# Scans of a recurrent layer moved from VectorE's projection stage into the first eight groups of the gate stage

**Profiler page.** The page is one execution under the profiler, slowest core; times in us unless marked ns, Lnnn a source line. Parts: engine busy times, 40 slices in busy tenths (PEclk is TensorE's granted clock), DMA queues, the critical chain, the costliest instruction groups (busy, mean ns, idle before and its releaser), DMA issues.

```text
span 1263.7 us, 22814 instructions; the slowest of 8 cores (1258.4 to 1263.7 us)
## 1 busy us (share of the span) xinstructions
PE 1183.4 (94%) x7712; PEld 765.7 (61%) x7760; DVE 647.4 (51%) x857; ACT 349.6 (28%) x661; POOL 635.5 (50%) x558
## 2 busy tenths in 40 slices
PE   4799799899989999899998999989999899989998
PEld 2345344687448854488446884468744786448843
DVE  3453633666256651766427664366625665176620
ACT  3133032232322322333222323223232232223301
POOL 1440118564385625766076651856428562576624
PEclk9899999899998999899998999989999899989999
DMA  8789921896229942499315981188622894219701
GB/s 226 204 273 246 315 78 50 240 260 185 51 76 264 261 123 62 136 259 258 77 56 183 257 245 34 50 236 259 189 51 61 268 254 135 67 67 242 226 2 66
DMA packets 82321, 208.35 MB, mean 165 GB/s; under 512 B 35872, under 2 KB 35872, under 8 KB 81440
## 3 DMA queue, kind: packets, MB, share of 16 engines
q1 hardware_dynamic: 42336, 156.78, 43.3%
q0 software_dynamic: 9440, 42.73, 10.4%
q10 hardware_dynamic: 30432, 7.39, 3.1%
HBM read 177.78 MB, written 26.21 MB: 161 GB/s over the span
## 4 chain that ended last, share of the span: by engine, by line
PE 86%; DMA 5%; DVE 4%; DVEq 3%; issue 1%; ACT 1%; POOL 0%; SPq 0%; ACTq 0%; POOLq 0%
PE pb L288 39%; PE pb L349 26%; PE pb L329 9%; PE pb L240 8%; PE pb L268 4%; DVEq L571 3%; DVE guT L561 2%; DMA boutb<-bout 2%; DMA wbuf<-wgu_t 2%; DMA xbuf<-xe 1%; DVE u L620 0%; DVE pu L617 0%; ACT guT L422 0%; POOL wbuf L772 0%; SPq L717 0%
## 5 line engine op out<-in xcount | busy, mean ns | idle before, releaser
L349 PE MATMUL pb<-wdfull,hbT 128*128 128x512 bf16 x1504 | 331.1, 379 | 1.7
L288 PE MATMUL pb<-tsum,wbuf 128*128 128x256 f16 x2688 | 327.1, 276 | 0.0
L288 PE MATMUL pb<-xnbT,wbuf 128*128 128x256 f16 x2016 | 258.6, 279 | 39.0 <-DVE u L620 38.7
L288 PEld LDWEIGHTS pb<-tsum,wbuf 128*128 128x128 f16 x2688 | 265.9, 99 | 33.9
L349 PEld LDWEIGHTS pb<-wdfull,hbT 128*128 128x128 bf16 x1536 | 150.4, 98 | 181.1
L288 PEld LDWEIGHTS pb<-xnbT,wbuf 128*128 128x128 f16 x2016 | 200.9, 100 | 69.9 <-issue 41.2
L561 DVE TENSOR_TENSOR_SCAN guT<-lam_sb,carry,guT 128x512 bf16<-128x512 f32 x64 | 141.2, 2271 | 148.5 <-ACT guT L422 148.5
L803 POOL TENSOR_TENSOR c<-c,s_sb 128x512 bf16<-128x512 bf16 x64 | 83.6, 1306 | 253.7 <-ACT c L477 247.8
L777 POOL TENSOR_TENSOR wbuf<-wbuf 128x1024 f16<-128x1024 f16 x84 | 178.6, 2126 | 17.0 <-DMA wbuf<-wgu_t 13.0
L441 ACT ACTIVATE silu<-c 128x256 bf16<-128x256 f32 x252 | 104.4, 414 | 176.8 <-DVE c L635 90.8
L785 POOL TENSOR_TENSOR hbT<-c,silu 128x256 bf16<-128x256 f32 x84 | 56.4, 671 | 187.9 <-ACT silu L441 187.9
(11 more groups left out here) (69 smaller groups left out, 840.6 us busy)
## 6 DMA issues: line engine op xcount, KB each, us to landing
wbuf<-sums SPq DMA_DIRECT2D x84, 768.0 KB, 6.0
wbuf<-wgu_t SPq DMA_DIRECT2D x84, 512.0 KB, 5.5
wbuf<-wgu_t SPq DMA_DIRECT2D x96, 256.0 KB, 6.1
out<-xbuf POOLq DMA_DIRECT2D x31, 512.0 KB, 3.0
xbuf<-xe POOLq DMA_DIRECT2D x7, 2048.0 KB, 10.7
wbuf<-wgu_t SPq DMA_DIRECT2D x12, 768.0 KB, 8.5
sums<-wbuf SPq DMA_DIRECT2D x12, 768.0 KB, 7.3
wdfull<-wd_t POOLq DMA_DIRECT2D x4, 1536.0 KB, 12.4
```

What stands on the lines that cost most here:

```text
L288: ins = eng.matmul(bank[:, half * 256:half * 256 + 256], w[:, half * 512 + kc * 128:half * 512 + kc * 128 + 128], rhs(kc), start=(first an ...
L349: ins = eng.matmul(pb[b][:, 0:512], hbT[:, c * T + m * 128:c * T + m * 128 + 128], wdfull[:, c * D + n * 512:c * D + n * 512 + 512], start ...
```

**Starting point.**

| What | Value |
|---|---|
| Time, median of 3 runs (lowest to highest) | 1267.97 us (1266.38 to 1268.16) |
| The profiled execution: its time, span of its slowest core | 1265.33 us, 1263.7 us |
| TensorE busy | 1183.4 us (94%) |
| VectorE, ScalarE, GpSimd busy | 647.4 (51%), 349.6 (28%), 635.5 us (50%) |
| Mean granted TensorE clock, all cores | 0.974 to 0.978 of full speed |
| TensorE waiting at L288 for `u4` (VectorE, L620) | 38.7 us in 7 waits, longest 6.3 us |
| Scans, 128x512, 64 of them: min, median, max | 1.250, 2.106, 4.785 us |

**Task.**

```python
xn = layernorm(x)
u = xn @ W_in.T + b_in
h[t] = exp(lambda_log) * h[t-1] + gamma * u[t]      # scan along the sequence, per channel
s = h @ W_out.T + b_out + xn
gate, up = xn @ wg.T, xn @ wu.T                     # 1024 -> 3072, weights int * 1/127
g = silu((silu(gate) * up) @ wd.T)                  # 3072 -> 1024
out = x + s * g
```

**Change tried.** VectorE no longer runs the eight scans of tiles 2 to 8 ahead of the first group. Scan `g` now follows the six operations of group `g`, for the groups 0 to 7, and the carry is saved after group 8. No other engine's program is changed.

```diff
         for k in range(1, NT + 1):
-            if k >= 2:
-                for ec in range(NK):
-                    scan(k, ec)
-                save_carry(k)
             for g in range(NG):
                 if k >= 2:
                     group(k, g)
+                    if g < NK:
+                        scan(k, g)
+                    if g == NK:
+                        save_carry(k)
                     continue
```

**Outcome.** About level: a run takes 0.27% less time than it did.

The kernel became a little faster: 1265.95 us against 1269.51 us (medians of 20 runs each), a ratio of 0.9973 (95% interval 0.9962 to 0.9984), where 1335 us had been forecast.

A forecast was written before the change was run, and what follows sets the result against it. TensorE was taken to set the pace in the gate stage of tiles 2 to 8. 1268 - 54 + 125 gave about 1338 us, put at 1335 since part of the scan may slip in; range 1262 to 1370.

The forecast's parts named there:

- The gain: Head of the gate stage, tiles 2 to 8: removing TensorE's wait and the low clock after it saves about 54 us.
- The clock term: In the 5 us after each head wait the grant is 0.55 with TensorE busy, 2.25 us lost per tile, seven tiles.
- what a scan costs a group: Gate stage: scan ends near 395.4, adds 2.3 us late, each of 56 groups stretches: 129 us, 125 net of slack.
- some 4 us of slack: Gate stage: slack taken off the 129 us of stretched groups, counted once per tile.
- The prediction's own rival: Gate-stage scans take their 2.1 us median, groups stretch 0.3 us, 17 us in all, about 1231 us; faster given 0.14.
- the sign: Whole kernel: slower at 0.82, faster at 0.14, within 0.2% at 0.04.
- a scan of 3.74 us: Scan from 360.1 to 363.8 us, ending 1.1 us after a GpSimd product begun behind it and not lengthened.

**Why the prediction was wrong.**

**The main cause.** The wait for eight scans at the head of the gate stage was removed, but most of the gain went into two new losses. Per core and over seven tiles, the gate stages took 570.0 us before. With GpSimd's fourth sum and the load of x both cut down, the changed kernel's stages took 514.3 us: 56 us were to be had. With only the load of x cut they took 557.4 us: the scans, held up by the fourth sum, cost 43 us. With nothing cut they took 553.3 to 570.1 us: the 2 MB of x, landing while TensorE wants weights, cost 3 us on average and 12 us on the slowest core (570.1 against 558.5 us). The time is the slowest core's, and its ratio is 0.9973. That it hardly moved is a coincidence of sizes: 56 us won, 43 and 12 lost. The two prices hang together: with only the fourth sum cut, the undisturbed cores' stages took 526.7 us on average, so that where the scans no longer slow TensorE the load of x costs some 12 us on the average core too.

**The gain was forecast rightly.** 38.7 us of waiting and 7 x 2.25 us of low clock were put at 54 us; the two cuts together show 56. The clock term is real: where TensorE stood for 5 us, its grant was 0.55 of full speed on average over the next 5 us, half speed (1.2 of 2.4 GHz) for nearly all of them; after the change the head of the stage was granted 1.00.

**The step that failed: what a scan costs a group.** The prediction let the scan wait for the fourth sum (GpSimd's weight sum, 2.13 us) and for both GpSimd products behind it, since they follow without a gap. The sum that TensorE waits for would then come 2.3 us late in each of 56 groups, and each group would stretch by that, 125 us in all after some 4 us of slack. Two things were wrong in it.

First, the scan does wait for the fourth sum, but not for the products: in a group of the kernel after, the fourth sum ends at 398.58 us, the scan at 399.66, and the product behind the sum takes 1.59 us in place of 0.67. A scan takes 2.58 us in place of 1.25, and the sum that TensorE waits for ends 3.93 us after the previous group's last VectorE operation (from 397.16 to 401.09) in place of 2.75. So it is 1.18 us late and not 2.3, which takes 63 us off the term.

Second, the slack is there in every group. A group lasts 6.9 us in place of 6.1, so that only 0.8 of the 1.18 us reach TensorE; 0.4 us are absorbed each time, 22 us in 56 groups where some 4 us had been taken off. (The prediction's own rival, scans of 2.1 us that stretch a group by 0.3 us, did count the slack in every group.) With both cuts the scans of one core had a median of 1.67 us, 0.4 above the bare 1.25, and its stages stayed at 73.4 us. With the load of x cut, a stage takes 79.5 us in place of 73.4, that is 6.1 us, or 43 us in seven tiles. The term was three times too large, and with it the sign came out wrong; with only the products corrected it would have been some 62 us, still more than the gain.

**The evidence was one row, and another stood beside it.** The prediction rested on a scan of 3.74 us that a GpSimd product, begun behind it, had kept out. Six microseconds later the same trace has the same pair of GpSimd operations, and a scan of VectorE queued against them. The two operations, from the timeline, and below them the scan (min/median/max ns, start):

```profile
364.97 2.78 POOL L763 TENSOR_TENSOR xnb<-xnb,boutb 128x1024 f16<-128x1024 f16 x1 [0.22 <-issue]
367.71 2.07 POOL L803 TENSOR_TENSOR c<-c,s_sb 128x512 bf16<-128x512 bf16 x1
```

```profile
L561 DVE TENSOR_TENSOR_SCAN guT<-lam_sb,carry,guT x1: 3075/3075/3075, 365.8 to 365.8; 128x512 bf16<-128x512 f32 x1
```

The scan took 3.08 us, to about 368.8, and so ended 1.1 us after the first of the two operations. The product that follows that operation without a gap took 2.07 us against 1.16 in the pair that the prediction used: it waited for the scan. The scans' median of 2.1 us over the kernel also spoke against waits as long as the one used.

The Trainium skill, SBUF — State Buffer, section Who interferes with whom, says that a VectorE instruction with two inputs in SBUF contends with a GpSimd instruction that reads SBUF, and that the pair of ports they share is locked exclusively. The trace agrees: the scan, which reads `guT` and a broadcast column of `lam_sb`, both in SBUF, ends 1.08 us after the fourth sum's end, close to its bare 1.25 us, while VectorE's adds of PSUM and SBUF keep their 0.69 us beside GpSimd's operations. By that rule alone, with the scan next in turn, its wait is the rest of the fourth sum, 398.58 - 397.08 = 1.50 us, which puts the scan at 1.50 + 1.25 = 2.75 us as an estimate; it measured 2.58. That the fourth sum holds the scan up is shown by narrowing it to 64 columns, after which the scans' median was 1.34 to 1.67 us; that the ports are the reason is not shown by a run of its own.

**The term that was missing: what the old wait hid.** The prediction did not look at the DMA at all. In the kernel before, on core 0 in tile 3, the 2 MB of x were asked for at 374.0 us, while TensorE stood (372.3 to 377.5 us). TensorE freed no weight buffer meanwhile, so no load of weights was issued between 372.3 and 381.1 us, and x landed in 8.8 us. In the kernel after, TensorE runs on and five loads of weights are issued in the first 10 us of x's load: the DMA engines are 0.93 to 1.03 busy, x takes 19.9 us and the weights' sums 10.2 us in place of 5.5, and TensorE waits up to 3.6 us for weights. Over the kernel the median load of x took 16.6 us on this core where it took 10.7. In the kernel before, cutting the load of x changed nothing (gate stages of 566.9 to 570.0 us against 567.0 to 570.6 on the four cores that can be compared).

**What to carry to other kernels.**

When a wait at the head of a stage is removed, list what else landed or drained during it, because that becomes the next wait; a cut of each suspected transfer, on both kernels, prices it. When two engines keep each other out, read several overlaps in the trace, both the one kept out and the one that was not, before multiplying one of them by 56; and take off the slack as often as the delay is counted, if the engine that waits sets the pace of each group anew. And with eight cores, read the stage on every core: a mean gain of 9.5 us was nearly nothing on the slowest.

**What was not expected of the hardware.**

Late weights help the scan. On core 3 of the changed kernel a fourth sum had to wait for weights, and so the scan had begun before it:

```profile
378.22 1.27 DVE L561 TENSOR_TENSOR_SCAN guT<-lam_sb,carry,guT 128x512 bf16<-128x512 f32 x1
379.04 2.38 POOL L777 TENSOR_TENSOR wbuf<-wbuf 128x1024 f16<-128x1024 f16 x1 [1.40 <-DMA wbuf<-wgu_t]
```

The scan kept its bare time and the fourth sum became longer, 2.38 us against 2.13. Some gate stages with late weights were therefore shorter than the 79.5 us of those with none: in the one of 77.4 us three of the eight scans took 1.27 us. The fastest core's sum, 553.3 us, lies under the 557 us that its stages took with the load of x cut. Why one GpSimd product went ahead of a waiting scan in the kernel before, at 361.56 us, and another, at 367.71 us, waited for it, is open; no run here tried it.
